# Regrouping the state rows of a convolution through DRAM, with the skip term on VectorE

### What does this kernel compute?

```python
xz = xn @ W_in.T + b_in
x_proj, z = jnp.split(xz, 2, axis=-1)
z = silu(z)
B_proj = x_proj @ W_B.T * dt.mean()                  # 16 states
...
x_mean = causal convolution of B_proj over time, one filter for each state
y = x_mean @ W_C.T + D_skip * x_proj
y = y * z
y = y @ W_out.T + b_out
return y + residual
```

### Which lines change?

A DRAM round trip for the layout, the skip term on VectorE.

The stages diag, tokens and spread are gone, and so are the tiles by_token, by_state, diag_skip and the eight-fold W_C. In their place a stage regroup on the SyncE queue writes Ysb to a DRAM tensor in four DMAs, waits for them, and reads it back as xmT, 16 states x 2048 tokens. The mixc stage is then one matmul over 16 rows and 512 columns for each chunk. The skip term is a VectorE operation, and gated a second one, from SBUF. The order of all stages is planned anew from the changed estimates.

```diff
+            def regroup():
+                b, f = place["toeplitz", 0]
+                e.wait_ge(read[b], f + 1)
+                for g in range(S // Q):
+                    e.dma_start(state_rows[Q * g:Q * (g + 1), :, :].rearrange("q j t -> j q t"), Ysb[32 * g:32 * g + NT, :, :]).then_inc(sem["y_rows"], 16)
+                e.wait_ge(sem["y_rows"], 16 * S // Q)
+                e.dma_start(xmT[:], state_rows.rearrange("s j t -> s (j t)")).then_inc(sem["regrouped"], 16)
...
-            def tokens_out():
...
-            def spread_out():
...
-            def diag():
...
+            def skip(c):
+                b, f = place["mixc", c, 0]
+                e.wait_ge(filled[b], f + 1)
+                e.scalar_tensor_tensor(YT[:, c, :], XP[:, tokens(c)], col("D_skip"), psum[:, b, :], ALU.mult, ALU.add).then_inc(read[b], 1)
 
             def gated(c):
-                b, f = place["skip", c, 0]
-                e.wait_ge(filled[b], f + 1)
+                b, f = place["mixc", c, 0]
                 e.wait_ge(sem["zs"], nv["bscale", c])
-                e.scalar_tensor_tensor(YT[:, c, :], psum[:, b, :], 0.5, ZS[:, tokens(c)], ALU.mult, ALU.mult).then_inc(read[b], 1)
+                e.wait_ge(read[b], f + 1)
+                e.scalar_tensor_tensor(YT[:, c, :], YT[:, c, :], 0.5, ZS[:, tokens(c)], ALU.mult, ALU.mult).then_inc(sem["y2"], 1)
...
-            def tokens_in():
...
-            def spread():
...
-            def skip(c):
...
-                e.matmul(psum[:, b, :], diag_skip[:], XP[:, tokens(c)], start=True, stop=False)
...
             def mixc(c):
-                (b, f), (bs, fs) = place["skip", c, 0], place["spread", 0]
-                e.wait_ge(sem["ld_mix"], 16)
-                e.wait_ge(read[bs], fs + 1)
-                for t in range(TPC):
-                    n, at = divmod(TPC * c + t, P // S)
-                    i = e.matmul(psum[:, b, tcol(t)], wc_tiles[:, at, :], by_state[:, n, :], start=False, stop=t == TPC - 1)
-                i.then_inc(filled[b], 1)
+                b, f = place["mixc", c, 0]
+                e.wait_ge(read[b], f)
+                e.wait_ge(sem["regrouped"], 16)
+                e.matmul(psum[:, b, :], wcT[:], xmT[:, tokens(c)], start=True, stop=True).then_inc(filled[b], 1)
```

More of the change, by code:

```diff
@@ L284, in stage_jobs @@
                 "bscale": lambda: [(DVE, 1100, [(PE, ("zgate", c)), (SCA, ("zgate", c)), (SCA, ("rate_clip",))], 0, [("zgate", c, 0)])],
-                "mixc": lambda: [(PE, 950, [(SCA, ("spread",)), (PE, ("skip", c))])],
-                "skip": lambda: [(PE, 880, [(PE, ("toeplitz",)), (SCA, ("proj", c)), (DVE, ("diag",))])],
-                "gated": lambda: [(DVE, 760, [(PE, ("mixc", c)), (DVE, ("bscale", c))], 0, [("skip", c, 0)]), (PE, 1600, [(DVE, key)] + [(SCA, ("ebias", r)) for r in range(EBIAS)])],
+                                "mixc": lambda: [(PE, 900, [(SPQ, ("regroup",))])],
+                "skip": lambda: [(DVE, 760, [(PE, ("mixc", c))], 0, [("mixc", c, 0)])],
+                "gated": lambda: [(DVE, 760, [(DVE, ("skip", c)), (DVE, ("bscale", c))]), (PE, 1600, [(DVE, key)] + [(SCA, ("ebias", r)) for r in range(EBIAS)])],
                 "ssmout": lambda: [(DVE, 700, [(PE, ("gated", c)), (GPS, ("residual", c))], 0, [("gated", c, 0)])]}[stage]()
@@ L315, in stage_jobs @@
               "conv_out": lambda: [(PE, 1600, [(PE, ("toeplitz",)), (DVE, ("scan",))]), (SCA, 630, [(PE, key)], 0, [("toeplitz", 0)])],
-              "diag": lambda: [(DVE, 130, [("in", "cols"), ("in", "first")])],
-              "tokens": lambda: [(PE, 460, [(SCA, ("conv_out",))]), (SCA, 400, [(PE, key)], 0, [key + (0,)])],
-              "spread": lambda: [(PE, 230, [(SCA, ("tokens",))]), (SCA, 350, [(PE, key)], 0, [key + (0,)])],
+              "regroup": lambda: [(SPQ, 4500, [(SCA, ("conv_out",))], 2300)],
               "lowmax": lambda: [(DVE, 350, [(DVE, ("lowpart", n)) for n in range(NFC)]), (PE, 200, [(DVE, key)])],
@@ L463, in tail_steps @@
     one = lambda stage, banks=(): [(stage, (c,), banks)]
-    return [one("skip", (ANY,)) + one("mixc"), one("gated", (ANY,)), one("ssmout")]
+    return [one("mixc", (ANY,)), one("skip"), one("gated", (ANY,)), one("ssmout")]
 def param_steps():
     one = lambda stage, args=(), banks=(): [(stage, args, banks)]
-    steps = [one("diag"), one("decay_exp"), one("step_exp"), one("step_clip"), one("rate")]
+    steps = [one("decay_exp"), one("step_exp"), one("step_clip"), one("rate")]
     steps += [one("rate_clip", (), (ANY,)) + one("powers", (0,))] + [one("powers", (n,)) for n in range(1, S // 2)]
@@ L480, in conv_steps @@
     one = lambda stage, banks=(): [(stage, (), banks)]
-    return [one("conv_in", (ANY,)), one("reverse", (ANY,)), one("state", (ANY,)), one("scan"), one("toeplitz", (ANY,)), one("conv_out"), one("tokens", (ANY,)), one("spread", (ANY,))]
+    return [one("conv_in", (ANY,)), one("reverse", (ANY,)), one("state", (ANY,)), one("scan"), one("toeplitz", (ANY,)), one("conv_out"), one("regroup")]
 def check_steps():
@@ L657, in build @@
     part_rows = nc.dram_tensor("part_rows", [NC, 2, PARTS, DK, NH, CH], BF16, kind="Internal").ap()
+    state_rows = nc.dram_tensor("state_rows", [S, NT, P], F32, kind="Internal").ap()
     scratch = nc.dram_tensor("kernel_rows", [S, 2 * P], F32, kind="Internal").ap()
@@ L665, in build @@
         read = [ctx.enter_context(nc.semaphore(f"read{b}")) for b in range(8)]
-        signals = ("x_in0 x_in1 x_in2 x_in3 ld_first ld_experts ld_rows ld_params ld_cols ld_idx ld_ssm ld_att ld_raw0 ld_raw1 fw_in0 fw_in1 k_out k_in ld_mix diag "
+        signals = ("x_in0 x_in1 x_in2 x_in3 ld_first ld_experts ld_rows ld_params ld_cols ld_idx ld_ssm ld_att ld_raw0 ld_raw1 fw_in0 fw_in1 k_out k_in y_rows regrouped "
                    "k_ones0 k_ones1 k_ones2 k_ones3 rope0 rope1 krows0 krows1 krows2 krows3 kparts0 kparts1 kparts2 kparts3 "
@@ L730, in build @@
         wbT = sb("wbT", [P, S])
-        wc_tiles = sb("wc_tiles", [P, P // S, D])
-        diag_skip = sb("diag_skip", [P, P])
+        wcT = sb("wcT", [S, D])
         meanw = sb("meanw", [P, P])
@@ L752, in build @@
         Ysb = sb("Ysb", [P, Q, P])
-        by_token = sb("by_token", [P, NT, S])
-        by_state = sb("by_state", [P, NT * S // P, P])
+        xmT = sb("xmT", [S, T])
         YT = th
@@ L840, in _ @@
             e.dma_start(wbT[:], dram["W_BT"]).then_inc(sem["ld_ssm"], 16)
-            e.wait_ge(sem["ld_ssm"], 64)
-            e.dma_start(wc_tiles[:].rearrange("p j d -> p (j d)"), dram["W_CT"]).then_inc(sem["ld_mix"], 16)
+            e.dma_start(wcT[:], dram["W_CT"]).then_inc(sem["ld_ssm"], 16)
+            e.wait_ge(sem["ld_ssm"], 80)
             e.dma_start(wide[:], dram["wide"].rearrange("k p d -> p k d")).then_inc(sem["ld_att"], 16)
@@ L908, in out_store @@
                 e.dma_start(yout[:, tile_rows(c), :], X[:, tile_rows(c), :]).then_inc(sem["y_out"], 16)
-            does = {"skew": skew, "lowpart": raw_in, "reload": reload, "rope": rope_load, "ones": ones, "rsplit": rsplit, "loadk": loadk, "loadq": loadq, "out": out_store}
+            does = {"skew": skew, "lowpart": raw_in, "regroup": regroup, "reload": reload, "rope": rope_load, "ones": ones, "rsplit": rsplit, "loadk": loadk, "loadq": loadq, "out": out_store}
             for stage, *args in plan.engines[SPQ]:
@@ L1115, in conv_out @@
                 e.activation(Ysb[:].rearrange("p q t -> p (q t)"), psum[:, b, :], ACT.Copy).then_inc(read[b], 1)
-            def tokens_out():
-                b, f = place["tokens", 0]
-                e.wait_ge(filled[b], f + 1)
-                e.activation(by_token[:].rearrange("p j (g q) -> p q g j", q=Q), psum[:, b, :].rearrange("p (q g j) -> p q g j", q=Q, j=J2)[:, :, :, 0:NT],
-                             ACT.Copy).then_inc(read[b], 1)
-            def spread_out():
-                b, f = place["spread", 0]
-                e.wait_ge(filled[b], f + 1)
-                e.activation(by_state[:].rearrange("p n t -> p (n t)"), psum[:, b, 0:NT * S], ACT.Copy).then_inc(read[b], 1)
             def rounding(n):
@@ L1231, in _ @@
                     "decay_exp": decay_exp, "step_exp": step_exp, "rate_clip": rate_clip, "powers": two_powers, "decays": decays,
-                    "krow": krow_out, "conv_in": conv_in, "reverse": reverse, "state": state, "conv_out": conv_out, "tokens": tokens_out, "spread": spread_out, "lowpart": rounding, "phase": phase,
+                    "krow": krow_out, "conv_in": conv_in, "reverse": reverse, "state": state, "conv_out": conv_out, "lowpart": rounding, "phase": phase,
                     "enter": enter, "glu": glu, "keep": keep, "keepv": keepv, "hid": hid, "down": down, "xcopy": xcopy, "rsum": rsum,
@@ L1396, in scan @@
                                      U[:].rearrange("p s j -> p (s j)"), 0.0, ALU.mult, ALU.add).then_inc(sem["scan"], 1)
-            def diag():
-                e.wait_ge(sem["ld_first"], 32)
-                e.wait_ge(sem["ld_cols"], 16)
```

(44 more changed lines are left out.)

### Where does the old version spend its time?

The page is one execution under the profiler, slowest core; times in us unless marked ns, Lnnn a source line. Parts: engine busy times, 40 slices in busy tenths (PEclk is TensorE's granted clock), DMA queues, the critical chain, the costliest instruction groups (busy, mean ns, idle before and its releaser), DMA issues.

```text
span 879.5 us, 14678 instructions
## 1 busy us (share of the span) xinstructions
PE 817.2 (93%) x4876; PEld 421.8 (48%) x4876; DVE 633.4 (72%) x1487; ACT 524.3 (60%) x1082; POOL 204.0 (23%) x275
## 2 busy tenths in 40 slices
PE   3986999899898899999999999999999998889997
PEld 3543674677576454443333333333333322257776
DVE  3875499755747899888978888988888870047563
ACT  2655335576563553666536666664667677848675
POOL 3799558710541031130000000000000000012020
PEclk9999999999899999999969999998999999999999
DMA  6200420100054113010030000000000000000000
GB/s 201 89 1 29 129 85 1 51 2 2 1 135 123 45 47 87 8 45 15 15 68 1 15 5 12 14 2 14 2 1 1 2 1 1 1 1 2 25 3 25
DMA packets 20310, 28.71 MB, mean 33 GB/s; under 512 B 3673, under 2 KB 14425, under 8 KB 19801
## 3 DMA queue, kind: packets, MB, share of 16 engines
q1 hardware_dynamic: 18338, 26.74, 10.4%
q10 hardware_dynamic: 864, 0.73, 0.2%
q0 software_dynamic: 1024, 0.13, 0.1%
HBM read 20.37 MB, written 4.21 MB: 28 GB/s over the span
## 4 chain that ended last, share of the span: by engine, by line
PE 76%; DVE 9%; POOL 6%; ACT 3%; issue 3%; DMA 2%; DVEq 0%; PEld 0%; PEldq 0%; SPq 0%; ACTq 0%; POOLq 0%
PE psum L1736 17%; PE psum L1847 16%; PE psum L1809 14%; PE psum L1830 13%; PE psum L1584 3%; DVE mpart L1506 3%; ACT prob L1220 2%; PE psum L1793 2%; PE psum L1715 1%; PE psum L1832 1%; PE psum L1811 1%; POOL normed L952 1%; DVE fg L1471 1%; DVE xn L1282 1%; PE psum L1856 1%
## 5 line engine op out<-in xcount | busy, mean ns | idle before, releaser
L1220 ACT ACTIVATE prob<-psum 128x512 f32<-128x512 f32 (+3 forms) x640 | 296.8, 537 | 181.0 <-PE psum L1830 94.5
L1506 DVE TENSOR_REDUCE mpart<-psum 128x1 f32<-128x512 f32 (+3 forms) x640 | 350.8, 603 | 54.7 <-PE psum L1809 31.5
L1847 PE MATMUL psum<-prob,vaug 128*9 128x512 f32 (+3 forms) x1280 | 155.2, 540 | 0.2 <-DVE cu L1533 0.2
L1736 PE MATMUL psum<-hidH,fw 128*128 128x512 f32 x288 | 117.3, 407 | 3.9 <-issue 3.4
L1736 PE MATMUL psum<-hidL,fw 128*128 128x512 f32 x288 | 114.1, 396 | 0.0
L1481 DVE TENSOR_TENSOR hidL<-fg,hidH 128x512 fp32r<-128x512 f32 x64 | 44.1, 691 | 61.4 <-ACT hidH L1181 61.4
L1809 PE MATMUL psum<-ks_early,qs_early 72*128 72x512 bf16 (+1 forms) x224 | 78.0, 373 | 4.4 <-DVE mpart L1506 2.0
L1830 PE MATMUL psum<-qs_early,ks_early 74*128 74x512 bf16 (+3 forms) x224 | 75.2, 368 | 3.5 <-ACT prob L1220 1.4
L1809 PE MATMUL psum<-ks_early,qs_late 72*128 72x512 bf16 (+1 forms) x224 | 76.3, 359 | 1.7 <-DMA qs_late<-part_rows 1.3
L1830 PE MATMUL psum<-qs_late,ks_early 74*128 74x512 bf16 (+3 forms) x224 | 70.1, 359 | 3.3 <-ACT prob L1220 2.4
L979 POOL TENSOR_TENSOR hidL<-fg,hidH 128x512 fp32r<-128x512 f32 x24 | 31.2, 1300 | 150.3 <-ACT hidH L1154 150.3
(11 more groups left out here) (187 smaller groups left out, 1281.1 us busy)
## 6 DMA issues: line engine op xcount, KB each, us to landing
fraw<-in_mlp_w SPq DMA_DIRECT2D x11, 256.0 KB, 2.7
fw<-fraw SPq DMA_DIRECT2D x11, 256.0 KB, 2.4
qs_early<-part_rows SPq DMA_DIRECT2D x24, 96.0 KB
ks_early<-part_rows SPq DMA_DIRECT2D x6, 384.0 KB
qs_late<-part_rows SPq DMA_DIRECT2D x24, 96.0 KB
ks_late<-part_rows SPq DMA_DIRECT2D x6, 384.0 KB
rope<-in_rope SPq DMA_DIRECT2D x8, 256.0 KB, 3.7
part_rows<-qparts SPq DMA_DIRECT2D x12, 128.0 KB, 3.1
```

The costliest lines, as they stand in the source:

```text
L1220: e.activation(prob[:, slot, lo:CH], psum[:, b, lo:CH], ACT.Exp, scale=SCALE).then_inc(read[b], 1)
L1506: e.tensor_reduce(mpart[:, s % 2, hh, t, k:k + 1], psum[:, b, 0:n], AX.X, ALU.max).then_inc(read[b], 1)
L1736: m = e.matmul(psum[:, b, :], wt, act, start=i == 0, stop=i == n - 1)
L1847: i = e.matmul(psum[32 * hh:32 * hh + DK + 1, b, lo:CH], vaug[:, k, G * g + hh, :], prob[:, slot, lo:CH], start=k == 0, stop=last, skip_gr ...
```

### How fast was the old version?

| | before |
|---|---|
| median of three runs | 881.3 us |
| profiled execution, its own time | 881.3 us |
| its span in the profile | 879.5 us |
| TensorE busy | 817.2 us (93%) |
| VectorE busy | 633.4 us (72%) |
| ScalarE busy | 524.3 us (60%) |
| GpSimd busy | 204.0 us (23%) |
| share of the chain that ended last | PE 76%, DVE 9%, POOL 6%, ACT 3%, issue 3%, DMA 2% |

### What did the forecast say?

The prediction took a serial chain behind Ysb, not TensorE's work, to bound the changed stretch. It summed 881.3 + 3.9 (later second half) + 1 (VectorE) = 886.2 us, called 886, range 883 to 890 us.

### Faster or slower?

New time over old: 1.0091, so slower.

| | before | after |
|---|---|---|
| median of 8 runs | 882.65 us | 892.84 us |
| lowest, highest | 880.59, 887.55 us | 889.69, 895.94 us |
| profiled execution, its span | 881.3 us, 879.5 us | 894.02 us, 892.2 us |
| TensorE busy | 817.2 us | 831.2 us |
| VectorE busy | 633.4 us | 634.5 us |

The ratio after to before is 1.0091, 95% interval 1.0061 to 1.012: the change costs 5 to 11 us. Over all 17 runs on record the kernel after has a median of 890.84 us, which 1.0091 fits better than the 892.84 us of the eight; its profiled execution (894.02 us) is one of six that took 894 us or more, with mean granted clocks of 0.965 to 0.969, while the other eleven took 888.2 to 891.3 us at 0.971 to 0.977, so its stretch at the low clock may be longer than that of most runs. TensorE has less to do in the changed stage, yet is busy for 14 us more over the whole program.

What follows compares the result with a forecast made beforehand.

Steps and rivals of the forecast that it cites:

- What bounds the stage: Changed stretch after Ysb (102.4 us): a serial chain sets the time, not TensorE's work; most removed work filled an unavoidable wait.
- the 9 us: TensorE work the change removes: skip matmuls (about 1.12 us a chunk), transposes and most of mixc, some 9 us.
- The round trip: Ysb through DRAM: writes land at 106.2 us, the read takes another 2.3 us, xmT there at 108.5 us or 109 to 109.5.
- the allowance for a held queue: DMA queue: if a weight load holds it, xmT arrives at 109 to 109.5 us instead of 108.5.
- the delay of the second half: Start of the second half, behind gated: moves by about 3.9 us, gated ending at about 111.7 us instead of 107.77.
- one mixc matmul pair: TensorE after xmT arrives: one pair takes 1.12 us and ends at about 110.2 us, before skip and gated on VectorE.
- the fall of the clock: During the wait: a way to end over 1% slower, as was a queue blocked several microseconds; over 1% slower had chance 0.13.
- VectorE's added work: VectorE: four more operations of 0.7 us, 2.8 us in all, partly where it is full; adds 1 us to the forecast.
- a chance of 0.13: Whole kernel: the chance given to ending slower by over 1%, through a blocked queue or a clock falling in the wait.
- the base: Whole kernel before the change: 881.3 us, the time to which the forecast added its terms.

### Why was the prediction wrong?

The main cause of the measured outcome is TensorE's clock. The change made TensorE wait for a DRAM round trip; its filler matmuls, which the program issues only to keep it busy, ended 2.38 us before the data came, and from 110 to 127 us it ran at 0.50 of full clock. With 11 more filler matmuls in that wait, and nothing else changed, the clock stayed at 1.00 and the kernel took 885.55 us in place of 892.84: of the 0.91% that the change cost, 0.65 points, some 5.7 us, went with the low clock (roughly 2 to 9 us by the intervals), and 0.26 points (interval 0.02 to 0.51), some 2.3 us, are all the rest.

Point by point:

- **What bounds the stage.** The prediction said a serial chain behind the tile Ysb, not TensorE's work, and that the matmuls taken away would give nothing back. That held: with the clock kept, the kernel without them was still no faster than before. It put that work at some 9 us, counting most of mixc; the rows give about 5: 4.0 us of skip matmuls and 1.0 us of transposes. The mixc stages are not shorter, with eight passes of 512 columns in about 4.0 us at full clock where there were 32 of 128 columns in 3.9. The sum did not use the 9 us.
- **The round trip.** It said that the regrouped rows would be there at 109 to 109.5 us; they were, at 109.26 us. That is in part luck: the last write and the read took 2.88 us each to land, against the 2.3 us taken from a 256 KB load on the same queue, while the last write was issued 0.4 us earlier than reckoned (103.48 us) and the allowance for a held queue was not needed.
- **The step that failed** is the delay of the second half, "about 3.9 us", and its premise that TensorE goes on at full clock when the data comes, one mixc matmul pair taking 1.12 us. The prediction named the fall of the clock only as a way to end over 1%, and put nothing of it into the sum. At 0.50, six mixc passes took 4.80 us in place of the 2.84 us of the kernel with the filled wait, and the first sum into X started 7.5 us late in place of 3.9: VectorE's second operation, which applies the gate, ended 4.6 us late (112.36 us), the output projection then stood another 1.7 us behind the mixc stages of two more chunks, and took 1.2 us longer itself. By the start of the MLP the delay was 10.8 us; with the wait filled it was 4.1. The Trainium skill, page "TensorE: Matmul & The Clock Gate", section "HAM oscillation — how this bites in real kernels", describes a kernel whose TensorE waits for a DMA and begins its next matmuls at half clock. The kernel with that wait left nearly empty agrees (6.1 us idle, first mixc matmuls at 0.50); in the changed kernel, after 2.38 us idle, the first of them still ran at full clock, and the fall came at about 110 us.
- **The order of the engines.** TensorE's plan runs three mixc stages ahead of the first output projection. The sum passed over that. At full clock it cost next to nothing: in the kernel with the filled wait the three ended at 112.64 us, 0.14 us behind the operation that the projection waits for (112.50). At half clock they ended 1.8 us behind it. The filled kernel's first sum was still 5.0 us late, 1.1 us more than forecast: mixc began at 109.80 us where 109.1 was reckoned, and the sum stood 0.3 us behind another chunk's skip operation on VectorE.
- **VectorE's added work.** The forecast added 1 us. With the skip term moved alone the kernel took 884.68 us, ratio 1.0012 with 1 inside the interval: 1 us is compatible with it, and it is too small to be resolved.
- **The sum and the range.** Without the clock the forecast was rather too high: 4.9 us over before, where the kernel with the clock kept was 2.3 us over (interval 0.2 to 4.5). The range of 883 to 890 us would have held that kernel (885.55). It was an estimate for one of two levels of the clock, with the other left to a chance of 0.13. Some 1.3 us of the miss is the base: 881.3 us was the median of three runs, and that of eight is 882.65.

Open: with the round trip but the skip term on TensorE, and its wait filled so that the clock held from 100 to 130 us, the kernel still took 890.26 us, about 6.7 us over before (0.0076 x 884). The same kernel without the added filler took 891.68 us over four runs; the intervals of the two ratios overlap (1.0046 to 1.0106, and 1.0062 to 1.015), so that no gain from filling this wait is shown. Its profile is 3.2 us behind before at the start of the MLP and 5.5 us at the attention maxima, but two traces of one other kernel differ by as much over that stretch, so this places nothing. So the gain of filling a wait was shown for the changed kernel's own plan only, and what costs the other plan its 6.7 us was not traced to a cause.

### What carries over to other kernels?

A wait of some microseconds put in front of TensorE can cost more than its length: price it at both clocks, and read off the trace whether the clock is still 1.00 when the data arrives and behind it. Here filler matmuls paid only when they reached the arrival: 24 that ended 2.38 us early were worth nothing (a single one in their place gave 887.03 us against 892.84, with intervals that overlap slightly), and 35 gave back 5.7 us. A filler count worked out from an estimated wait might therefore err on the long side: the 35 ended some 0.3 us after the data was there (estimated from the read's issue at 106.96 us and its 2.6 us to landing), and the kernel gained all the same. And when work is replanned after a change, read the DMA queue's order again: with one weight reload ahead of the writes the arrival came 7.8 us after the tile was written, in place of 7.1.

### What did the runs show of the hardware?

Where the clock fell, seen from the idle stretch, differed. In the changed kernel TensorE was idle from 107.0 to 109.4 us and the clock fell at about 110; in the kernel with the skip term put back it was idle for 2.22 us, to 111.56, and the clock fell after 114; with the wait left nearly empty it was idle from 102.7 to 108.8 us, and the clock fell within that, shortly before 108. With the skip term moved alone and no round trip, 116 to 119 us ran at 0.56 although no idle stretch of TensorE from 100 us up to there had lasted 1 us. Once low the clock stayed so for 17 us in the changed kernel, for 10 us in both traces of the kernel with the empty wait, and for 3 to 4 us in the kernel with the skip term put back, although TensorE's row shows it busy nearly throughout. The longest low stretch was not behind the longest idle stretch: 2.38 us of idle was followed by 17 us, 6.14 us by 10. The Trainium skill, page "TensorE: Matmul & The Clock Gate", section "What's actually happening", calls throttled the default state from which activity releases the engine. These low stretches too ended while TensorE was busy, but a busy row did not end them soon.

A microsecond at the low clock was not a microsecond lost: 17 us at 0.50 do the work of 8.5 us at full clock, so that at most 8.5 us could be lost, and the start of the MLP moved by 6.7 us (176.8 against 170.1).

Small transfers landed little faster than large ones: the four writes of Ysb (32 KB each, in rows of 512 bytes) took 1.8 to 2.9 us to land, with a median of 1.9, and the read back (128 KB) 2.88 us, where loads of 256 KB on the same queue had a median of 2.3 to 2.7 us. Nor was the landing steady: the last write, which the read waits for, took 2.88 us in the changed kernel, 3.14 us with the skip term put back and 1.69 us with the wait left nearly empty, so that the round trip took 7.1, 7.8 and 5.7 us. What sets it was not tested.
